# Cross-attention and a lookup-table FFN: v's second half, the first lookups, the held transfers and the second batch's jobs in other places of the schedule

## What was changed

- v's second half (("v", 0, 1)) is projected between the first steps and after the first maxima, into the bank of ps_t that q's second half had; q's second half goes into ps_o. It was projected in turn 3. The matmuls on zeros in the ramp (KEEP) are gone.
- Ahead of turn 0 SyncE and GpSimd wait for the first maxima's transfer (`max0_in`) before they issue the second batch's rows and context, the stack of the first batch's second half and two of its masks; the second batch's context is loaded there and not in turn 4.
- Lookups run from turn 0 and not 2; turns 53 and 55 have one lookup each and not two. Both halves of the first one-hot are made ahead of turn 0.
- VectorE no longer makes the low parts of k's and q's second half: GpSimd does.
- The second batch's jobs are k, q, v, v, k, q in turns 9, 11, 15, 19, 23, 25, and were q, k, v, v, q, k in 9, 11, 13, 19, 23, 25. Its stacks are issued in turns 15 and 17 (14 and 17), and the fourth stack of a batch in turn 4 or 5 and not 0. In a turn SyncE issues the spread words ahead of the stacks.
- The table's scales are made in turn 29 and not 1, and the second batch is normalised one turn later. The FFN's first rows are loaded in turn 17 of the second batch (18), their statistics taken in turn 21 (23) and their parts made in turns 22 and 23, one tile in each (both in 24).

```diff
@@ -52,7 +52,7 @@
 SEL_AT = {"q": (SEL2, SEL1 - 4), "k": (SEL2 - 2, SEL1)}
-WARM, KEEP = 26, (3, 5)
+WARM = 26
 EXTRA = 3
@@ -76,12 +76,12 @@
 EARLY = 6
-V_LATE = 3
-NEXT_JOBS = {9: "q", 11: "k", 13: "v", 19: "v", 23: "q", 25: "k"}
+NEXT_JOBS = {9: "k", 11: "q", 15: "v", 19: "v", 23: "k", 25: "q"}
+STACK_TURNS = (4, 5)
 MAX_TURNS = ((6, 13, 20, 28), (4, 12, 20))
-TWICE = (53, 55, 57, 59, 61)
-LOOK_TURN = sorted(TWICE + tuple(range(2, 63)))
+TWICE = (57, 59, 61)
+LOOK_TURN = sorted(TWICE + tuple(range(0, 63)))
@@ -104,15 +104,13 @@
         made.append(("max", b + s // 4, s % 4))
-    if b == 0 and m == V_LATE:
-        made.append(("v", 0, 1))
     if m in NEXT_JOBS and not last:
...
 FIRST = first_entries()
-HELD = [("k", 0, 1), ("v", 0, 0), ("q", 0, 1)]
+HELD = [("k", 0, 1), ("v", 0, 0), ("v", 0, 1), ("q", 0, 1)]
 RING = FIRST + [e for b in range(B) for m in range(TURNS) for e in entries_of(b, m)]
@@ -134,7 +132,7 @@
-    return (LOOK_TURN[2 * k - 3] + 1 + t) if k > 1 else 1 + k + k * t
+    return (LOOK_TURN[2 * k - 3] + 1 + t) if k > 1 else t
@@ -373,7 +371,7 @@
         if e in HELD:
-            return (ps_t[:, 0, :], ps_j[:], ps_t[:, 1, :])[HELD.index(e)]
+            return (ps_t[:, 0, :], ps_j[:], ps_t[:, 1, :], ps_o[:])[HELD.index(e)]
         at = 2 * (PLACE[e] % RINGS)
@@ -471,7 +469,7 @@
                 half, g2 = s // 2, s % 2
-                for which, name in enumerate("kq" if b == 0 else "qk"):
+                for which, name in enumerate("kq"):
                     dst, parts = {"q": (qs, QPART), "k": (ks, KPART)}[name]
@@ -501,8 +499,10 @@
                 spread_words(sp, j)
+            sp.wait_ge(max0_in, 32)
             sp.wait_ge(hold_done, len(HELD))
             load_rows(1)
+            load_context(1, 1)
             stack(0, 2, 0)
@@ -513,24 +513,21 @@
                 for turn in range(TURNS):
-                    if turn == 0:
+                    for j in range(REPS, -(-GROUPS // 2)):
+                        if spread_turn(j) == b * TURNS + turn:
+                            spread_words(sp, j)
+                    if turn == STACK_TURNS[b]:
                         stack(b, 3, b * TURNS)
-                    if turn == V_LATE + 1 and not last:
-                        filled(sp, ("v", 0, 1))
-                        load_context(1, 1)
                     if turn in (2, 10, 18, 26):
                         gather(b, turn // QTURNS)
-                    if turn == 14 and not last:
+                    if turn == 15 and not last:
                         stack(b + 1, 0, b * TURNS + QTURNS)
...
                         stack(b + 1, 1, b * TURNS + 2 * QTURNS)
-                    if turn == 18 and last:
+                    if turn == 17 and last:
                         load_group(0)
...
                         stack(b + 1, 2, b * TURNS + 3 * QTURNS)
-                    for j in range(REPS, -(-GROUPS // 2)):
-                        if spread_turn(j) == b * TURNS + turn:
-                            spread_words(sp, j)
@@ -608,12 +605,17 @@
                 load_indices(k)
+            for k in range(FIRST_GROUPS, FIRST_GROUPS + IDXS - 1):
+                load_indices(k)
+            mask_values(0, 0, 0)
+            pool.wait_ge(max0_in, 32)
             pool.wait_ge(mrow_out, 16 * (2 * MASKS + B))
...
                 spread_mask(pool, 0, s)
-            for k in range(FIRST_GROUPS, FIRST_GROUPS + IDXS):
-                load_indices(k)
-            mask_values(0, 0, 0)
+            load_indices(FIRST_GROUPS + IDXS - 1)
+            for cuts, name in enumerate("kq"):
+                cut_low(pool, (name, 0, 1), 2 + cuts)
+            mask_values(0, 0, 1)
@@ -664,10 +666,8 @@
                         load_tm(b, par)
-                    if turn == 7 and not last:
+                    if turn == 8 and not last:
                         inv_std(b + 1)
-                    if b == 0 and turn == V_LATE + 1:
-                        mask_values(0, 0, 1)
                     if turn % QTURNS == 0 and (b > 0 if turn == 0 else not last):
@@ -676,13 +676,13 @@
                     if not last and NEXT_JOBS.get(turn - 1) == "v":
-                        mask_values(b + 1, 1 - par, turn // (TURNS // 2))
-                    if not last and turn - 2 in NEXT_JOBS and NEXT_JOBS[turn - 2] in "qk":
-                        which = "qk".index(NEXT_JOBS[turn - 2])
-                        cut_low(pool, ("qk"[which], b + 1, turn // (TURNS // 2)), b * 4 + 4 + 2 * (turn // (TURNS // 2)) + which)
+                        mask_values(b + 1, 1 - par, (turn - 1) // (TURNS // 2))
+                    if not last and turn - 2 in NEXT_JOBS and NEXT_JOBS[turn - 2] in "kq":
+                        which = "kq".index(NEXT_JOBS[turn - 2])
+                        cut_low(pool, ("kq"[which], b + 1, turn // (TURNS // 2)), b * 4 + 4 + 2 * (turn // (TURNS // 2)) + which)
                     if turn in (26, 27, 29):
                         (send_inverse, spread_inverse, store_rows)[(26, 27, 29).index(turn)](b, 0)
-                    if turn == 24 and last:
+                    if turn == 22 and last:
                         f_inv_std(0)
@@ -765,9 +765,9 @@
                                        ACT.Copy).then_inc(look_out, 1)
-                    if not last and m - 1 in NEXT_JOBS and NEXT_JOBS[m - 1] in "qk":
-                        which = "qk".index(NEXT_JOBS[m - 1])
-                        raise_part(("qk"[which], b + 1, m // (TURNS // 2)))
+                    if not last and m - 1 in NEXT_JOBS and NEXT_JOBS[m - 1] in "kq":
+                        which = "kq".index(NEXT_JOBS[m - 1])
+                        raise_part(("kq"[which], b + 1, m // (TURNS // 2)))
                     for k in range(FIRST_GROUPS, GROUPS):
@@ -779,15 +779,16 @@
             take_stack(("qs", 0, 0))
+            take_stack(("ks", 0, 0))
+            for k in range(3):
+                make_words(act, k)
             raise_part(("k", 0, 1))
-            take_stack(("ks", 0, 0))
-            for k in range(4):
-                make_words(act, k)
+            make_words(act, 3)
             make_diagonals()
...
             max_rows(act, 0)
+            take_stack(("qs", 0, 1))
             raise_part(("q", 0, 1))
-            take_stack(("qs", 0, 1))
             act.wait_ge(blank_out, 16)
@@ -1020,11 +1021,13 @@
             take_max(0, 0)
-            take_v(0, 0, 0)
+            for half in range(2):
+                take_v(0, 0, half)
+            for t in range(2):
+                hot(0, t)
+            cut_high(("k", 0, 1), 2)
             take_rows(0, 0, 1, "q")
-            for cuts, name in enumerate("kq"):
-                cut_high((name, 0, 1), 2 + cuts)
-                cut_low(dve, (name, 0, 1), 2 + cuts)
+            cut_high(("q", 0, 1), 3)
...
@@ -1062,10 +1064,8 @@
                 for m in range(TURNS):
-                    for k in range(GROUPS):
+                    for k in range(1, GROUPS):
                         if hot_turn(k, 1) == b * TURNS + m:
-                            if k == 0:
-                                hot(k, 0)
                             hot(k, 1)
@@ -1076,27 +1076,26 @@
                             take_rows(of, 1 - par, n, name)
-                    if not last and m - 2 in NEXT_JOBS and NEXT_JOBS[m - 2] in "qk":
-                        which = "qk".index(NEXT_JOBS[m - 2])
-                        cut_high(("qk"[which], b + 1, m // (TURNS // 2)), 4 * b + 4 + 2 * (m // (TURNS // 2)) + which)
+                    if not last and m - 2 in NEXT_JOBS and NEXT_JOBS[m - 2] in "kq":
+                        which = "kq".index(NEXT_JOBS[m - 2])
+                        cut_high(("kq"[which], b + 1, m // (TURNS // 2)), 4 * b + 4 + 2 * (m // (TURNS // 2)) + which)
                     for k in range(1, GROUPS):
...
                             hot(k, 0)
-                    if m == 1 and not last:
+                    if m == 29 and not last:
                         table_unscale()
-                    if m == 6 and not last:
+                    if m == 7 and not last:
                         norm_stats(b + 1)
-                    if m == 8 and not last:
+                    if m == 9 and not last:
                         normalise(b + 1)
...
                         masked_inverse(b, par, 0)
-                    if m == 23 and last:
-
+                    if m == 21 and last:
                         f_norm(0, 0)
-                    if m == 24 and last:
-                        parts(0, 0)
+                    if m in (22, 23) and last:
+                        parts(0, 0, m - 22)
                     if m == 27 and last:
...
@@ -1236,6 +1236,7 @@
                     pe.wait_ge(ones_rdy, 1)
+                    pe.wait_ge(hold_out, len(HELD))
                 for i in range(4):
@@ -1249,22 +1250,22 @@
             keep_warm(WARM)
-            for n, e in enumerate(FIRST):
+            for e in FIRST:
                 fill(e)
...
                 if e == ("mask", 0, 0):
```

(26 more changed lines are left out.)

## The program it belongs to

```python
def _L0_xattn_ref(target, source, target_mask, source_mask, Wq, bq, Wk, bk, Wv, bv):
    # SIZE = 256, HEADS = 16, HEAD_DIM = 16, NEG = 1000000.0
    q = jnp.einsum('oc,bct->bot', Wq, target) + bq[None, :, None]
    k = jnp.einsum('oc,bcs->bos', Wk, source) + bk[None, :, None]
    v = jnp.einsum('oc,bcs->bos', Wv, source) + bv[None, :, None]
    ...
    dot = jnp.einsum('bhdt,bhds->bhts', q, k) / math.sqrt(HEAD_DIM)
    mask = target_mask[:, :, :, None] * source_mask[:, :, None, :]
    dot = mask * dot - (1.0 - mask) * NEG
    amap = jax.nn.softmax(dot, axis=-1) * mask
    out = jnp.einsum('bhts,bhds->bhdt', amap, v)
    return out.reshape(b, HEADS * HEAD_DIM, t)

def _L0_ffn_ref(x, lut, gate_idx, up_idx, down_idx):
    def _ghost_linear(x, idx, lut):
        w = lut[idx]
        return jnp.einsum('bsh,oh->bso', x, w)
    gate = _ghost_linear(x, gate_idx, lut)
    up = _ghost_linear(x, up_idx, lut)
    h = jax.nn.silu(gate) * up
    return _ghost_linear(h, down_idx, lut)

# x, ctx_2048: (16, 256, 512); lut has 16 entries; gate_idx, up_idx: (1376, 512); down_idx: (512, 1376)
x = x + _L0_xattn_ref(_layernorm(x, axis=-1), ctx_2048, mask_Bx1x2048_fk1, mask_Bx1x2048_fk1, ...)
x = x + _L0_ffn_ref(_layernorm(x, axis=-1), L0_ffn_lut, L0_ffn_gate_idx, L0_ffn_up_idx, L0_ffn_down_idx)
return x
```

## The kernel as it stood

| what | value |
|---|---|
| time, median of 3 runs (lowest, highest) | 305.6 us (304.62, 306.6) |
| the profiled execution: its own time | 302.6 us |
| its span, slowest core (all cores) | 300.6 us (294.0 to 300.6) |
| busy, of the span: PE, DVE, ACT, POOL | 92%, 66%, 50%, 25% |
| PE busy in 30 to 35, 35 to 40, 40 to 45, 45 to 50 us (core 2) | 3.12, 2.18, 4.30, 5.00 us |
| granted clock there | 1.00, 0.70, 0.50, 0.78 |
| PE busy and clock in 140 to 145, 145 to 150 us (core 2) | 3.52 us at 1.00, 3.78 us at 0.66 |
| PE busy in 180 to 200 us (core 2) | 16.53 of 20 us |
| DMA share in 30 to 35, 35 to 40, 40 to 45 us (core 2) | 1.03, 0.98, 0.55 |
| VectorE busy in the 40 slices of the span, in tenths | 6689688977797958956899866751355471344411 |

### One profiled run, no edit

How to read it: one execution, slowest core, us unless ns; L and a number is a source line. 1 busy time by engine, 2 the same in 40 slices (tenths; PEclk the granted TensorE clock), 3 DMA queues, 4 the chain that set the end, 5 groups by cost and what they waited for, 6 DMA issues and landing times.

```text
span 300.3 us, 6162 instructions; the slowest of 8 cores (294.0 to 300.6 us)
## 1 busy us (share of the span) xinstructions
PE 276.7 (92%) x2456; PEld 143.5 (48%) x2456; DVE 197.2 (66%) x333; ACT 149.1 (50%) x221; POOL 76.2 (25%) x112
## 2 busy tenths in 40 slices
PE   8989589879899999989799998699899999999996
PEld 3455235233435333333233333244788855888765
DVE  6689688977797958956899866751355471344411
ACT  1363445747487767678697889456411111111100
POOL 7384202211162124482144321141113000000000
PEclk9999959999999999999999999789999999999999
DMA  4849965872569573799568672521122000000001
GB/s 127 225 111 281 333 151 94 261 229 94 173 149 286 204 248 65 189 323 302 172 210 282 201 241 102 176 80 37 22 72 96 11 2 35 35 3 0 2 35 36
DMA packets 23132, 42.75 MB, mean 142 GB/s; under 512 B 4716, under 2 KB 6964, under 8 KB 23104
## 3 DMA queue, kind: packets, MB, share of 16 engines
q1 hardware_dynamic: 16384, 27.73, 29.1%
q0 software_dynamic: 5024, 13.69, 16.5%
q10 hardware_dynamic: 1696, 0.94, 1.0%
HBM read 16.84 MB, written 2.51 MB: 64 GB/s over the span
## 4 chain that ended last, share of the span: by engine, by line
PE 53%; DVE 7%; issue 7%; SPq 5%; DMA 5%; ACT 1%; POOL 0%; ACTq 0%; DVEq 0%
PE ps_j L1172 10%; PE ps_u L1331 9%; PE ps_d L1348 8%; PE ps_g L1331 8%; PE ps_o L1240 5%; DMA spread<-words 5%; PE ps_s L1180 4%; PE ps_t L1180 3%; SPq L417 2%; DVE mx L904 2%; SPq L481 2%; PE ps_s L1155 2%; PE ps_s L1150 1%; DVE onehot L915 1%; PE ps_g L1348 1%
## 5 line engine op out<-in xcount | busy, mean ns | idle before, releaser
L759 ACT ACTIVATE probs<-ps_t 128x1024 f32<-128x1024 f32 x64 | 65.4, 1023 | 36.3 <-PE ps_t L1180 35.5
L904 DVE TENSOR_REDUCE mx<-ps_s 128x2 f32<-128x1024 f32 x64 | 76.6, 1218 | 7.2 <-PE ps_s L1180 7.0
L1172 PE MATMUL ps_j<-onehot,diag 128*32 128x512 fp8e4 (+1 forms) x976 | 65.1, 388 | 6.2 <-DVE onehot L915 5.0
L915 DVE TENSOR_SCALAR onehot<-spread,bits 128x1024 uint32<-128x1024 uint32 (+1 forms) x66 | 49.3, 783 | 14.6 <-DMA spread<-words 9.2
L766 ACT ACTIVATE w<-ps_j 128x512 f16<-128x512 f32 (+1 forms) x61 | 36.2, 594 | 9.2 <-PE ps_j L1172 8.1
L1172 PEld LDWEIGHTS ps_j<-onehot,diag 128*32 128x32 f16 x976 | 20.9, 97 | 40.1 <-issue 18.5
L576 POOL DMA_DIRECT2D idx_sb<-idx x33 | 20.8, 632 | 66.4 <-ACT words L434 66.3
L1240 PE MATMUL ps_o<-probs,vt 128*17 128x512 f32 x256 | 35.1, 624 | 0.0
L809 ACT ACTIVATE sil<-ps_g,scales 128x256 f32<-128x256 f32 (+1 forms) x22 | 10.4, 473 | 49.4 <-PE ps_g L1331 46.2
L1180 PE MATMUL ps_t<-qs,ks 64*128 64x512 f32 x128 | 29.1, 451 | 4.7 <-DMA qs<-mt 3.1
L1331 PE MATMUL ps_u<-xt,w 128*128 128x256 f16 (+1 forms) x264 | 32.4, 273 | 1.1 <-DVE hf L1114 1.1
(11 more groups left out here) (142 smaller groups left out, 240.4 us busy)
## 6 DMA issues: line engine op xcount, KB each, us to landing
spread<-words SPq DMA_DIRECT2D x64, 256.0 KB, 4.5
idx_sb<-idx POOLq DMA_DIRECT2D x32, 256.0 KB, 4.7
qs<-qp SPq DMA_DIRECT2D x12, 128.0 KB, 3.9
ks<-kp SPq DMA_DIRECT2D x12, 128.0 KB, 3.3
xn<-x SPq DMA_DIRECT2D x2, 512.0 KB, 6.8
cm<-ctx SPq DMA_DIRECT2D x2, 512.0 KB, 7.6
num<-o_sb SPq DMA_DIRECT2D x32, 32.0 KB
rows<-x POOLq DMA_DIRECT2D x4, 256.0 KB, 3.8
```

The lines of the kernel that those rows point to most:

```text
L759: act.activation(probs[:, g % 2, 2 * pp:2 * pp + 2, :], ps_t[:], ACT.Exp, scale=0.25).then_inc(exp_done, 1)
L904: dve.tensor_reduce(mx[:, s % 2, col:16:8], place_of(("step", b, n)), X, ALU.max).then_inc(ring_out, 1)
L915: ins = dve.tensor_scalar(onehot[:, k % 2, t, :, 0:n], half, (3, 1)[t], bits16[:].bitcast(U32), (ALU.logical_shift_left, ALU.logical_shift ...
L1172: ins = pe.matmul(look_place(n)[Q * g:Q * g + Q, 0:wide], diag[:, part, e, :], ones[:, e // 2:2 * wide:2], start=e == 0, stop=e == LQ - 1)
```

## A guess before measuring

TensorE was taken to set the time, busy 92% of the span. The terms summed to 10.5 us, of which about 7.5 was kept, giving 298.0 us, range 293.0 to 303.5; faster by over 1% had chance 0.84.

## On the chip

Faster: a run takes 3.9% less time than it did.

| | before | changed |
|---|---|---|
| time, median (lowest to highest, 4 runs each) | 305.11 us (302.57 to 306.6) | 292.94 us (292.06 to 293.83) |
| ratio, 95% interval | | 0.961 (0.9533 to 0.9686) |
| spans of the 8 cores | 294.0 to 300.6 us | 286.7 to 290.3 us |
| mean granted clock of the cores | 0.976 to 0.988 | 0.992 to 1.000 |
| time at half clock, mean of the cores | 11.9 us | 3.0 us |

The last row is worked out as twice the span times one minus the mean clock, for each core. The change won 12.2 us; 7.6 had been forecast (305.6 to 298.0). In some executions the cores of one die show a lower clock and take 4% to 11% longer, and such executions are left out of every median in this document.

The account below looks back on a forecast made before the run.

Parts of the forecast that it names:

- The transfers held back: In the ramp, the first maxima land sooner, so turn 0's first scores start at 34.5 us, not 37: 2.5 us.
- v's projection: Moving it from turn 3 into gaps where TensorE waits for VectorE's maxima was to win its 2.05 us.
- Two lookups to turns 0 and 1: Two lookups leave the doubled turns at the end for turns 0 and 1, which have room: 2 us in all.
- Spread words ahead of stacks: The one-hot wait of 2.71 us and the half-clock lookup of 1.90 behind it should mostly go: 2 us.
- The FFN rows: Normalised two turns sooner and split over two turns, they ease TensorE's wait of 2.00 us: 1 us.
- The clock: Work in turns 0 and 1 may shorten the half-clock stretch there; 1 of the 3 us was counted.
- VectorE nearly full: VectorE is nearly full from turn 0 to 12 and waits return elsewhere, so about 7.5 of 10.5 us was kept.
- The strongest argument for a slower kernel: Held-back transfers crowd the queue in turns 0 to 6; TensorE idles 5 us, its clock falls: 309 us.

## Looking back

### Why the prediction was right in direction and came out 5 us too high

The main cause of the gain of 12.2 us (305.1 to 292.9) is that TensorE's waits went, and with them work at half clock, at three places: in the first turns, at the boundary of the batches, and near the end of attention. By the start of each turn's first scores, median of the cores, turn 12 came 3.3 us earlier (73.8 to 70.5; turn 0 4.0 earlier), turns 34 to 40 took 14.4 us and not 17.7, and turns 52 to 63 took 24.6 and not 30.2. Three parts of the change carry it: with v's second half put back in turn 3 the kernel took 297.0 us against 293.3 beside it; with the FFN rows put back in their old turns 295.9; with both the lookups' turns and SyncE's order and stack turn at the boundary put back 297.7. These losses, 3.7, 2.6 to 2.9 and 4.4 to 5.2 us, add up to 10.7 to 11.8. They were measured one at a time in the changed kernel, so that they need not add.

That the kernel would be faster by well over 1% was right. The forecast of 298 us was 5 us too high, and the lower end of its range, 293.0, a hair above what was measured. The terms that added up to it were mixed: two were worth nothing and three were too small, and a sum in which these cancel in part is not a mechanism confirmed.

**The transfers held back: 2.5 us forecast.** It had been said that the first maxima land sooner when rows, context, stack and masks wait for them, so that turn 0 starts 2.5 us earlier and the end too. The event came and the gain did not. With only the hold taken out again, turn 0 fell back by 2.4 us (32.8 to 35.2), just as forecast, yet turn 4 came 1.1 to 2.0 us earlier and the kernel took 292.1 us, no slower. The step that failed is the one from "turn 0 starts earlier" to "the end comes earlier". The one-hots of turn 1 are what turn 2 waits for, and VectorE had them ready at 40.8 us with the hold and at 39.8 without it (median of the cores): with the hold one more VectorE operation fell beside GpSimd's work and took 2.5 us and not 0.43 on seven of the eight cores. TensorE waited 1.8 to 2.5 us in turn 2, and its clock halved behind that on five cores.

**v's projection: 2.05 us forecast, 3.7 measured.** It had been priced by its own matmuls, since it moves from turn 3 into gaps ahead of turn 0. With v put back in turn 3 these took their 2.05 us there again, and the gaps were free: turn 0 came no earlier without it (33.6 and 33.1). What the prediction missed is who else waits for v: the second batch's context overwrites what v's projection reads. With v in turn 3, context and mask (768 KB) are issued just ahead of the second maxima (two transfers of 8 KB), and TensorE waits 3.4 to 4.6 us for these at turn 8 on every core. With v early, the context's load is issued at the start of turn 0 (33.1 to 34.0 us on core 4) and that wait is 1.2 to 1.9. The kernel before had v in turn 3 too and waited only 0.6 to 1.3 there: its stack had been issued by 41.4 us, and the maxima were sent 8 us behind the context (50.9 and 58.8, core 2) and not 3. So 3.7 us is what v's place is worth beside the rest of the change; alone in the kernel before it may be worth less, which was not tried, and turn 12 of the kernel with v put back (75.3) comes later than in the kernel before (73.8), with two lookups more done by then.

**Two lookups to turns 0 and 1: 2 us forecast, nothing measured.** "Turns 0 and 1 have room" failed. With the lookups alone put back, turn 12 came 1.7 us earlier, turn 52 2.0 earlier, and the kernel took 292.5 us against 292.9. TensorE did idle in those turns, 0.86 us of it for ScalarE's exponential (core 4, turn 1), yet two lookups of 1.05 us made the turns behind them later by most of their length. Why the idle time did not take them in was not isolated.

**Spread words ahead of stacks: 2 us forecast, 4.4 to 5.2 measured, by another road.** It had been said that issuing the spread words ahead of the stacks removes a one-hot wait of 2.71 us at the boundary. With only SyncE's order and the stack's turn put back the kernel took 293.2 us and turn 40 stayed; with only the lookups put back the stretch from turn 34 to 40 took 14.8. With both put back it took 17.7, as before the change, with a one-hot wait of 4.70 on one core and a lookup at 1.90 behind it. Lookups from turn 2 put spreads in turns 28 and 32, where stacks stand; lookups from turn 0 put them in 26, 30 and 34. Either remedy is enough. Of the 4.4 to 5.2 us (297.7 against 293.3, 292.9 and, with the lookups alone put back, 292.5), 3.3 stand between turns 34 and 40.

**The FFN rows: 1 us forecast, 2.6 to 2.9 measured.** It had been said that rows normalised sooner and one tile at a time ease a one-hot wait of 2.00 us near the end. The mechanism was right and the term was mis-sized: it was half of that one wait. With the rows in their old turns TensorE waited 1.3 to 3.7 us there on every core, behind VectorE's block of six operations, and on four cores worked at half clock behind the wait, with lookups at 1.90 in place of 1.05. Turn 63 came 3.4 us later.

**The clock: 1 of 3 us counted.** The prediction let work in turns 0 and 1 win back 1 us of a loss at half clock that it put at 3, a figure for which it showed no row. The time at half clock fell from 11.9 to 3.0 us, mean of the cores. Work that takes 8.9 us at half clock takes 4.5 at full, so up to 4.5 us of the gain is clock by this estimate. Most of it lies in the first turns (8.3 to 2.9 us at half clock between 28 and 76 us); at the boundary only two of the eight cores had been at half clock, near the end three, which is 0.8 and 1.6 us in the mean. The mechanism that was named is there: with the two early lookups put back the first turns had 5.1 us at half clock and not 2.9. But that kernel was no slower, so these 2.2 us were not worth anything at the end.

**VectorE nearly full, 3 us kept back for waits that return.** VectorE was busy 7 to 9 tenths in the slices of turns 0 to 12 of the kernel before. Waits did return (1.81 in turn 2), but they had already eaten the hold's own gain; what the reserve took off was needed by the terms that were too small. VectorE's load was not the limit: with its two low parts given back to it the kernel took 292.3 us, no slower.

**The strongest argument for a slower kernel** was that the held-back transfers would crowd turns 0 to 6, idle TensorE for 5 us and halve its clock. The DMA share was 0.96 and 1.03 in 40 to 50 us on core 4, and TensorE's waits in turns 0 to 6 were not for them; half-clock work did return in turn 2 on five cores, through VectorE. With v put back in turn 3 the crowding came true at turn 8.

What stays open: the 4.0 us at turn 0. The hold is 2.4 of it, and the first maxima are sent 0.6 us sooner (30.9 to 30.2, median of the cores); the last 1.0 was not isolated. The new order of the second batch's projections, its later normalisation and the table's scales in turn 29 were not put back in any run.

### What to carry to other kernels

Follow the start of every turn through the whole schedule before and after: an earlier start is worth only what is left of it at the end (here a lead of 2.0 us at turn 4 was 1.2 at turn 63, one of 2.0 at turn 52 was 0.3, and neither showed in the time), and the lumps in such a table show where to look for what pays. Price a wait of the bounding engine together with the half-clock work behind it, and look at all cores for it, since the same wait of 1.8 us was followed by half clock on five cores and not on two. When a producer is moved, ask what its inputs' buffer is waiting to hold next, and what small transfer that load will stand in front of.

### What the runs showed of the hardware

VectorE's and GpSimd's operations stretched each other. A one-hot pair (two tensor_scalar of 128x1024) took 1.40 to 1.41 us alone, 2.3 on seven cores of the changed kernel, and 4.37 on core 2, with GpSimd's tensor_tensor operations beside it; one tensor_scalar of 128x512 took 2.53 in place of 0.42. With GpSimd's two products of low parts taken away, the pair took 1.40 on every core. A reduction from PSUM beside a GpSimd product stayed at 1.21, and GpSimd's masking took 1.48 in place of 1.04. The Trainium skill, "SBUF — State Buffer", section "Who interferes with whom", says that VectorE in a two-port mode and GpSimd contend for one shared pair of ports, that whoever issues first has it for the whole instruction, and that tensor_reduce never contends on trn2; the durations here agree for tensor_scalar and for the reduction. Who issued first they do not settle: the operation of 2.53 begins at 34.97 us, while GpSimd was still issuing DMAs, and GpSimd's product at 35.90.

The maxima's transfer of two times 8 KB landed 2.5 us after its issue began (30.31 to 32.84) when the others were held back, 5.0 when they were not (30.50 to 35.52). The second maxima's landed in 3.8 in the changed kernel, and in 6.9 when a spread of four 256 KB transfers, 768 KB of loads and another such spread had been put in the queue from 6 us before it to 1 us behind it (50.69 to 57.56, the maxima at 56.85), although it is issued by ScalarE and they by SyncE. The Trainium skill, "DMA: Bandwidth & Descriptors", section "Issuing engines are not separate DMA queues", says that transfers of different issuing engines run on the same 16 DMA engines and interleave; by that, a small transfer is not sheltered by an issuer of its own, and the wait of 4.53 us agrees.
